# A graph layer's last node sums: 128-row alignment, selection matrices from ScalarE, six row buffers, column numbers loaded four at a time

## The diff under test

The last part's buckets are padded to 128 rows like the others, which makes 57 quads of it where there were 69, with each tile added by itself. Its picks are made by ScalarE as Relu(1 - (column - row)^2), a row-number copy, four squares and one Relu a quad. Its quads come through six buffers, three of them in `work`. VectorE reads the columns of a quad's four tiles with one call, in the last part and in the edge loop.

```diff
-ALIGN = (P, P, P, 2 * P)
-QUADS = (78, 66, 57, 69)
+ALIGN = (P, P, P, P)
+QUADS = (78, 66, 57, 57)
 Q_FIRST = tuple(sum(QUADS[:g]) for g in range(4))
 N_QUADS = sum(QUADS)
 N_TILES = 4 * N_QUADS
-SPARE = (N_TILES + 5 * NB) * P
+SPARE = (N_TILES + 4 * NB) * P
...
 RING = 3
+DEEP = 2 * RING
...
+        ph += [work[:, i * 4 * ROW:(i + 1) * 4 * ROW].rearrange("p (t c) -> p t c", t=4) for i in range(DEEP - RING)]
+        OFF = 4 * ROW * (DEEP - RING)
+        off = work[:, OFF:OFF + 4 * P].rearrange("p (t n) -> p t n", t=4)
+        row_f = [work[:, OFF + 4 * P + 4 * i:OFF + 4 * P + 4 * i + 4] for i in range(2)]
...
-                    if ALIGN[g] == P:
-                        sp.dma_start(by_node[bass.ds(first, P), :], zeros[:]).then_inc(later_var[g - 1], 16)
-                    else:
-                        sp.dma_start(by_node[bass.ds(first, 2 * P), :].rearrange("(a p) c -> p a c", p=P),
-                                     zeros_n.to_broadcast([P, 2, ROW])).then_inc(later_var[g - 1], 16)
+                    sp.dma_start(by_node[bass.ds(first, P), :], zeros[:]).then_inc(later_var[g - 1], 16)
...
 
             landed(N_SUPER)
+            for i in range(RING, DEEP):
+                load(Q_FIRST[3] + i - RING, i)
+            for i in range(RING):
+                sp.wait_ge(seg_ready, 4 * (Q_FIRST[3] - RING + i + 1))
+                load(Q_FIRST[3] + RING + i, i)
             sp.dma_start(gw_sb, gate_w.rearrange("(k p) n -> p k n", p=P)).then_inc(bc_in, 16)
             for dst, src in ((lg_bc, ln_g), (lb_bc, ln_b)):
                 sp.dma_start(dst, row(src)).then_inc(bc_in, 16)
-            for i in range(RING):
-                sp.wait_ge(seg_ready, 4 * (Q_FIRST[3] - RING + i + 1))
-                load(Q_FIRST[3] + i, i)
-            with sp.Fori(0, QUADS[3] // RING - 1) as it:
-                for i in range(RING):
-                    sp.wait_ge(seg_ready, it * (4 * RING) + 4 * (Q_FIRST[3] + i + 1))
-                    load(it * RING + Q_FIRST[3] + RING + i, i)
+            with sp.Fori(0, QUADS[3] // DEEP - 1) as it:
+                for i in range(DEEP):
+                    sp.wait_ge(seg_ready, it * (4 * DEEP) + 4 * (Q_FIRST[3] + i + 1))
+                    load(it * DEEP + Q_FIRST[3] + DEEP + i, (i + RING) % DEEP)
+            for i in range(QUADS[3] % DEEP):
+                first = QUADS[3] // DEEP * DEEP + i
+                sp.wait_ge(seg_ready, 4 * (Q_FIRST[3] + first - DEEP + 1))
+                load(Q_FIRST[3] + first, (first + RING) % DEEP)
...
+            IN_LOOP = Q_FIRST[3] // RING
+
+            def row_of(m, i, n):
+                slot = (i + RING) % DEEP
+                act.wait_ge(ph_in[slot], 16 * (n + 1 + (IN_LOOP if slot < RING else 0)))
+                act.sem_inc(act_pass, 1)
+                act.activation(row_f[i % 2], ph[slot][:, :, HID].bitcast(I32), ACT.Copy).then_inc(row_ready, 1)
+
+            def last_pick_of(m, i, n, more=True):
+                act.wait_ge(row_ready, m + 1)
+                act.wait_ge(last_pick, m + AHEAD)
+                act.sem_inc(act_pass, 1)
+                for e in range(4):
+                    o = act.activation(off[:, e, :], iota_f[:], ACT.Square, bias=row_f[i % 2][:, e:e + 1], scale=-1.0)
+                o.then_inc(off_ready, 1)
+                if more:
+                    row_of(m + 1, (i + 1) % DEEP, n + (i + 1) // DEEP)
+                act.wait_ge(off_ready, m + 1)
+                act.wait_ge(seg_ready, 4 * m + 4 * (Q_FIRST[3] - RING + 1))
+                act.sem_inc(act_pass, 1)
+                act.activation(pick[i % RING], off, ACT.Relu, bias=1.0, scale=-1.0).then_inc(last_pick, 1)
+
+            act.sem_inc(last_pick, AHEAD)
+            row_of(0, 0, 0)
+            with act.Fori(0, QUADS[3] // DEEP) as it:
+                for i in range(DEEP):
+                    last_pick_of(it * DEEP + i, i, it)
+            for i in range(QUADS[3] % DEEP):
+                last_pick_of(QUADS[3] // DEEP * DEEP + i, i, QUADS[3] // DEEP, i + 1 < QUADS[3] % DEEP)
+
             def last(g, n, slot):
                 if exists(g - 1, N_GROUPS):
...
-                if new_quad:
-                    pe.wait_ge(pick_ready, q + 1)
+            def sums(tile, e, slot, bank, behind):
+
                 if e % 2 == 0:
                     pe.wait_ge(add_ready, tile + (2 - behind + AHEAD))
-                half = 0 if together else e % 2
-                nc.tensor.matmul(bank[:, half * HID:(half + 1) * HID], pick[slot][:, e, :], ph[slot][:, e, 0:HID],
-                                 start=not together or e % 2 == 0, stop=not together or e % 2 == 1).then_inc(seg_ready, 1)
+                nc.tensor.matmul(bank[:, e % 2 * HID:(e % 2 + 1) * HID], pick[slot % RING][:, e, :], ph[slot][:, e, 0:HID],
+                                 start=True, stop=True).then_inc(seg_ready, 1)
 
             def step(t, n, k, a):
                 def some_sums(unit):
...
-            last_sums(Q_FIRST[3] - RING, False)
-            with pe.Fori(0, QUADS[3] // RING) as it:
-                last_sums(it * RING + Q_FIRST[3], True)
+            def last_sums(first, slot):
+                for e in range(4):
+                    tile = first * 4 + e
+                    sums(tile - e % 2, e, slot, last_bank[(4 * slot + e) // 2 % 6], 12)
+
+            for i in range(RING):
+                pe.wait_ge(pick_ready, Q_FIRST[3] - RING + i + 1)
+                last_sums(Q_FIRST[3] - RING + i, i)
+            with pe.Fori(0, QUADS[3] // DEEP) as it:
+                for i in range(DEEP):
+                    pe.wait_ge(last_pick, it * DEEP + i + 1 + AHEAD)
+                    last_sums(it * DEEP + Q_FIRST[3] + i, (i + RING) % DEEP)
+            for i in range(QUADS[3] // DEEP * DEEP, QUADS[3]):
+                pe.wait_ge(last_pick, i + 1 + AHEAD)
+                last_sums(Q_FIRST[3] + i, (i + RING) % DEEP)
...
-            def add(tile, bank, half, together=False):
-
-                at = ve.value_load(win_row[0:1, bass.ds(tile, 1)], min_val=0, max_val=NB * HID)
+            def columns_of(q):
+
+                return nc.values_load_multi_w_load_instructions(
+                    win_row[0:1, bass.ds(q * 4, 4)], engines=[mybir.EngineType.DVE], min_val=0, max_val=NB * HID)[1]
+
+            node_cols = [None, None]
+
+            def add(tile, at, bank, half):
+
                 node = agg[:, bass.ds(at, HID)]
                 ve.wait_ge(seg_ready, tile - half + 2)
                 ve.wait_ge(add_ready, tile + AHEAD)
-                V.tensor_tensor(node, node, bank[:, half * HID:(half + 1) * HID], ALU.add).then_inc(add_ready, 1 + together)
+                V.tensor_tensor(node, node, bank[:, half * HID:(half + 1) * HID], ALU.add).then_inc(add_ready, 1)
 
             def rest1(s, q):
                 ve.wait_ge(a1_ready, s + 1)
...
             N_COUNT = 4 * (UNROLLED - 2)
 
             def step(t, n, k, a):
+                def columns(i):
+                    if sums_on(t, a):
+                        node_cols[i % 2] = columns_of(quad(n, i))
+
                 def sum_of(j):
                     if sums_on(t, a):
-                        add(tile_of(n, k, j), sum_bank[(3 * k + j // 2) % 2], j % 2)
+                        i, e = (6 * k + j) // 4, (6 * k + j) % 4
+                        add(tile_of(n, k, j), node_cols[i % 2][e], sum_bank[(3 * k + j // 2) % 2], j % 2)
 
                 def pick_of(i):
...
                     rest2(t, k, 0, a2a_ready, lo2a_ready)
                 if exists(t - 1):
                     rest2(t - 1, k + 1, 1, a2b_ready, lo2b_ready)
+                if k % 2 == 0:
+                    columns(3 * k // 2)
                 sum_of(0)
                 if exists(t - 2):
                     product(t - 2, n, k - 2, 0, a)
...
                 sum_of(3)
                 if exists(t - 1):
                     rest3(t - 1, k + 1, 0)
+                if k % 2 == 0:
+                    columns(3 * k // 2 + 1)
                 sum_of(4)
...
-            def last_sums(first, uses, together, more):
-                for i in range(RING):
-                    for e in range(4):
-                        if e == 2 and (more or i + 2 < RING):
-                            picks(first + i + 2, (i + 2) % RING, uses + (i + 2) // RING)
-                        if not together or e % 2 == 1:
-                            add((first + i) * 4 + e - together, last_bank[(4 * i + e) // 2], 0 if together else e % 2, together)
-
-            for i in range(2):
-                picks(Q_FIRST[3] - RING + i, i, (Q_FIRST[3] - RING) // RING)
-            last_sums(Q_FIRST[3] - RING, (Q_FIRST[3] - RING) // RING, False, True)
-            with ve.Fori(0, QUADS[3] // RING - 1) as it:
-                last_sums(it * RING + Q_FIRST[3], it + Q_FIRST[3] // RING, True, True)
-            last_sums(N_QUADS - RING, N_QUADS // RING - 1, True, False)
+            def last_sums(first, slot):
+                cols = columns_of(first)
+                for e in range(4):
```

(7 more changed lines are left out.)

## The program it belongs to

```python
h = jnp.maximum(_layernorm(x), 0.0)
rbf = jnp.exp(-0.5 * ((d[:, None] - centers) / (jnp.abs(widths) + EPS_W)) ** 2)
r = _silu((rbf * env[:, None]) @ rbf_w1 + rbf_b1) @ rbf_w2 + rbf_b2
W = _silu(r @ filt_w1 + filt_b1)
W = _silu(W @ filt_w2 + filt_b2) @ filt_w3 + filt_b3
msg = (h[col] @ node_w + node_b) * W
agg = jax.ops.segment_sum(msg, row, num_segments=6250)
hh = h + agg
out = layernorm(hh) * ln_g + ln_b
return x + out * jax.nn.sigmoid(out @ gate_w + gate_b)
```

## The kernel as it stood

| what | value |
|---|---|
| median of 3 runs | 2707.11 us (2706.32 to 2711.46) |
| the profiled execution, its span | 2707.66 us, 2705.9 us |
| busy over the span: PE, DVE, ACT, POOL | 83%, 70%, 52%, 63% |
| last message write issued; first quad of the last part picked | 2413.41 us; 2423.99 us |
| last add of the last part begins | 2587.36 us |
| first matmuls of two successive pairs of tiles, in the last part | 2501.37, 2502.33 us |
| ScalarE busy between 2405 and 2582 us | 0.00 us |

### One profiled run, no edit

How to read it: one execution, slowest core, us unless ns; L and a number is a source line. 1 busy time by engine, 2 the same in 40 slices (tenths; PEclk the granted TensorE clock), 3 DMA queues, 4 the chain that set the end, 5 groups by cost and what they waited for, 6 DMA issues and landing times. The chain is left out here.

```text
span 2705.9 us, 53269 instructions
## 1 busy us (share of the span) xinstructions
PE 2249.6 (83%) x12110; PEld 1765.4 (65%) x12110; DVE 1900.1 (70%) x4411; ACT 1406.9 (52%) x2232; POOL 1702.6 (63%) x1611
## 2 busy tenths in 40 slices
PE   5687666666678699999999999999999999958866
PEld 4465555455566577777777777777777777746655
DVE  7367777777765377777776777777777777736688
ACT  4476444445467466666666565666666665510012
POOL 0457656566577777777777777777777777750000
PEclk9799778888799799999999999999999999979988
DMA  9746666333344567787776656566666656548833
GB/s 318 229 103 212 214 194 215 101 107 107 99 150 133 188 202 224 211 247 229 245 230 212 202 188 202 184 199 189 206 191 197 200 191 200 177 139 233 237 107 129
DMA packets 376715, 509.99 MB, mean 188 GB/s; under 512 B 69297, under 2 KB 299985, under 8 KB 376658
## 3 DMA queue, kind: packets, MB, share of 16 engines
q1 hardware_dynamic: 286130, 282.54, 36.0%
q0 software_dynamic: 76800, 213.16, 23.5%
q10 hardware_dynamic: 13728, 13.67, 1.5%
HBM read 316.58 MB, written 192.61 MB: 188 GB/s over the span
## 5 line engine op out<-in xcount | busy, mean ns | idle before, releaser
L636 POOL DMA_INDIRECT by_node<-work,target x784 | 855.2, 1091 | 360.2 <-issue 214.6
L622 POOL DMA_INDIRECT work<-hn_tab,dst_c x784 | 828.3, 1057 | 250.1 <-issue 212.5
L938 PE MATMUL z3a<-a_p,f_p 128*128 128x512 f32 x1176 | 408.0, 456 | 35.5 <-DVE a_p L1230 35.4
L1230 DVE TENSOR_TENSOR a_p<-stage,a_p 128x512 fp32r<-128x512 f32 x392 | 268.1, 692 | 227.4 <-ACT a_p L750 163.2
L919 PE MATMUL wa<-f_p,a_p 128*128 128x256 f32 x2352 | 394.7, 318 | 0.0
L767 ACT ACTIVATE stage<-z3a,fb_sb 128x512 f32<-128x512 f32 x196 | 134.7, 687 | 472.9 <-PE z3a L938 472.9
L919 PE MATMUL wb<-f_p,a_p 128*128 128x256 f32 x2352 | 357.6, 298 | 0.0
L919 PEld LDWEIGHTS wa<-f_p,a_p 128*128 128x128 f32 x2352 | 346.1, 213 | 15.6 <-issue 0.3
L938 PE MATMUL z3b<-a_p,f_p 128*128 128x512 f32 x1176 | 344.5, 402 | 0.0
L919 PEld LDWEIGHTS wb<-f_p,a_p 128*128 128x128 f32 x2352 | 313.7, 194 | 15.6
L938 PEld LDWEIGHTS z3a<-a_p,f_p 128*128 128x128 f32 x1176 | 227.6, 199 | 140.6 <-issue 59.4
(11 more groups left out here) (196 smaller groups left out, 3927.3 us busy)
## 6 DMA issues: line engine op xcount, KB each, us to landing
x_sb<-by_node SPq DMA_DIRECT2D x270, 528.0 KB
work<-dist SPq DMA_DIRECT2D x196, 128.0 KB
work<-env_d SPq DMA_DIRECT2D x196, 128.0 KB
by_node<-zeros SPq DMA_DIRECT2D x115, 132.0 KB, 3.1
by_node<-zeros SPq DMA_DIRECT2D x4, 3300.0 KB, 27.7
by_node<-zeros SPq DMA_DIRECT2D x49, 264.0 KB
x_sb<-x SPq DMA_DIRECT2D x20, 640.0 KB, 5.8
work<-hn_tab,dst_c POOLq DMA_INDIRECT x784
```

The lines of the kernel that those rows point to most:

```text
L622: pool.indirect_dma_start(out=hn_g[q][j // 2][:, (j % 2) * HID:(j % 2 + 1) * HID], out_offset=None, in_=hn_tab, in_offset=bass.IndirectOff ...
L636: pool.indirect_dma_start(out=by_node, out_offset=bass.IndirectOffsetOnAxis(ap=target[q][:, j:j + 1], axis=0), in_=mrow[q][:, j, :], in_of ...
L938: i = nc.tensor.matmul(z3[m][:], f2_p[wi][:, kk, m * P:(m + 1) * P], a2_p[c1][ai][:, kk, :], start=kk + term == 0, stop=kk + term == 3)
L1230: V.tensor_tensor(a2_p[k % 2][1][:, m, :], a2[m], a2_p[k % 2][0][:, m, :].bitcast(F32), ALU.subtract).then_inc(done, 1)
```

## Expected

In the last part no engine was full before and ScalarE was to become the bound; in the edge loop PE was busy 95%. The sum 2707 - 27.6 - 3 + 2 - 10 - 1 gave about 2667 us, range 2645 to 2688.

## Measured

New time over old: 1.0188, so slower.

The changed kernel took 2763.1 us (2762.07 to 2771.88, 4 runs) against 2709.28 us (2706.32 to 2714.96): a ratio of 1.0188, interval 1.0162 to 1.0215. It is 1.9% slower where 1.5% faster was forecast. The profiled execution's span is 2760.4 us, against 2705.9 us.

What follows compares the result with a forecast made beforehand.

Steps and rivals of the forecast that it cites:

- Twelve quads less save 12 x 2.3 = 27.6 us: Last part: 57 quads instead of 69, at about 2.3 us each, save 27.6 us, all on the path.
- the VectorE term: Last part, per quad: four adds of 0.42 us, 1.7 us plus gaps, with a 0.31 us column load and register steps, some 2.1 us.
- A quad costs VectorE some 2.1 us and ScalarE about 2.25 us, so ScalarE is the bound: Last part: ScalarE becomes the bound at about 2.25 us a quad, gaining another 3 us; its longer first chain loses some 2 us.
- ScalarE at 2.25 us a quad: Last part: four squares at about 0.3 us, a copy 0.2, a Relu 0.65 and waits, estimated 2.1 to 2.4 us a quad.
- Fewer loads in the edge loop return 10 us: Edge loop: one bank's matmuls wait 59 us for picks; fewer column loads on VectorE return perhaps 10 us of it.
- Halved zeros are worth 1 us: Zeros written for the last part halve, worth 1 us.
- The way to slower: ScalarE's serialized picks take 3.0 us a quad, lumped loads stall VectorE in the edge loop: 2720 us; slower's chance 0.03.

## Looking back

### Why the prediction was wrong

The main cause of the slower kernel is the 128-row alignment of the last part, together with what an add costs VectorE's queue, the stream in which VectorE also works through column loads, range checks and addresses. The alignment removes 12 of 69 quads but makes VectorE add each tile by itself, 228 adds for 138. Alone in the kernel before, it made the last part 72.0 us longer (279.6 against 207.6 us) and the whole 1.0201 times as long. Each add with a column load of its own occupies VectorE's queue for about 1 us (load 0.31 us, range check, address) though the add itself is 0.42 us. The second cause is the load of four in the edge loop: alone in the kernel before, it made that stretch 34.7 us longer by its trace, and the kernel 1.0083 times as long.

- **Twelve quads less save 12 x 2.3 = 27.6 us.** This failed. The quads did go, but 2.3 us is the rate of quads with two adds, and a quad with four adds took 3.56 us: 57 x 3.56 = 203 us of work where 69 x 2.3 = 159 us stood. The stretch itself rose by less, 32.8 us, because its first add began 35 us after the last `z` add (2436.6 us) and not 48 us. The four adds were counted in the VectorE term, which is the next step and is what was mis-sized.
- **A quad costs VectorE some 2.1 us and ScalarE about 2.25 us, so ScalarE is the bound.** The VectorE term was mis-sized: in the changed kernel's trace a quad took VectorE 3.56 us. The term counted four adds, one load and 0.1 us of register steps, and left out that the queue works through four range checks of 0.28 us each in a row and then the address, 1.90 us from the last add of a quad to the first of the next, and that the other adds come 0.55 us apart and not 0.42 us. With the range checks left out the same kernel's last part took 188.9 us instead of 240.4 us, and the whole kernel 0.9877 times the time before: there the forecast direction came true, but VectorE was still the bound, at 2.4 to 2.5 us a quad.
- **ScalarE at 2.25 us a quad.** The size was right, its place as the bound was not: of the kernels run, only the one with the 256-row alignment and single column loads put back had ScalarE as its bound, with a turn of 2.24 us. That kernel, which keeps ScalarE's picks and the six buffers, was faster than before, ratio 0.9934; its last part was 197.0 us against 207.6 us.
- **Fewer loads in the edge loop return 10 us.** The sign was wrong: +32.4 us. The sum of queue work falls, but it comes in one piece ahead of operations that TensorE waits for; the wait for picks of the matmuls into bank `cps` rose from 59.2 us to 95.1 us. (TensorE was busy 94% of this stretch before, 1367 of 1450 us, not 95%.) Leaving the range checks out took the stretch from 1472.9 to 1442.6 us, single loads to 1435.4 us. Without range checks the load of four still gained nothing on the 1440.5 us of before, so no run shows the hoped-for 10 us. With the columns loaded by twos it was 1457.7 us although the total work is larger. That shortening the piece in its place takes the loss away is shown by leaving out the range checks; that its length counts and not the total is supported by the twos, but with them the same wait for picks was 109.0 us, longer than with fours, so this wait alone does not explain the loss, and how much each placing of a piece costs was not separated.
- **Halved zeros are worth 1 us.** Undersized. The head was 928.6 to 934.2 us in the five kernels with 128-row alignment and 939.3 to 944.7 us in the three with 256 rows, about 12 us between the means. The kernel before with the alignment alone changed had 929.5 us against 939.3 us, so the gain is the alignment's. The large writes of zeros before 900 us, first before and then after the change, show four writes of 3300 KB become 1716 KB; that these bytes are the cause is argued from this and was not tested by themselves:

```profile
by_node<-zeros SPq DMA_DIRECT2D x4, 3300.0 KB, 27.7
...
by_node<-zeros SPq DMA_DIRECT2D x4, 1716.0 KB, 18.4
```

```profile
by_node<-zeros SPq DMA_DIRECT2D x8, 1716.0 KB, 19.6
```

- **The way to slower** named lumped column loads in the edge loop, which is what happened, but beside a ScalarE chain of 3.0 us a quad, which did not, and gave 2720 us. Doubled adds with VectorE's queue as the bound were in no way to slower, and a chance of 0.03 for slower was far too small.

The last part, one change after the other: ScalarE's picks and the six buffers took it from 207.6 to 197.0 us, the alignment from 197.0 to 269.3 us, the load of four from 269.3 to 240.4 us. Such a series adds up to +32.8 us by its making; what bears it out is that the alignment cost 72.3 us in it and 72.0 us alone in the kernel before. With +32.4 us of the edge loop and -10.7 us of the head it makes +54.5 us, the difference of the two spans.

### What to carry to other kernels

Charge an engine for its queue as well as for its busy time: before changing the number of operations whose address comes from memory, read in the chain how long the queue takes from one to the next (here about 1 us for a 0.42 us add), and multiply by the new count. Work that is padding for one engine may be what lets another do half as many operations. Bringing loads together saves loads, but not their range checks, and puts them all ahead of one operation.

### What the runs showed of the hardware

- A load of four register values took 0.34 us, of one 0.31 us, but of two 0.535 us (median of 385 in the edge loop). Why was not tried.
- Each range check of a loaded value cost about 0.28 us of VectorE's queue: a register step of 0.18 to 0.19 us, a test of 0.02 us, and gaps of 0.03 to 0.04 us. The Trainium skill, page "Perfetto Trace Analysis", section "Summary: the profiler window per engine type", says that a sequencer's semaphore wait and propagation are outside what the profiler shows of it. The gaps between queue steps in these traces are mostly 0.03 to 0.05 us and stand as "issue"; from 2500 to 2507 us of the changed kernel "issue" is 22.9% of the chain. Whether these gaps are that propagation, no run here shows.
- A narrow ScalarE operation costs more than its share of a wide one: 128 columns took 0.39 us by the profile and 0.32 us from one to the next, 512 columns 0.63 us.
